# Self-attention score tiles of 8 positions by 16 heads re-cut to 16 positions by 8 heads

## The chip, the cores and the metric

The kernel runs on one core of a Trainium2 chip. The metric is device time in microseconds (us). The core has five engines with an instruction stream each: TensorE (PE in the profile, with its weight loads as PEld), VectorE (DVE), ScalarE (ACT), GpSimd (POOL) and SyncE (SP, which here only issues DMAs). They work in parallel and wait for each other on semaphores; within one engine's stream instructions run in the order in which they were written.

## The reference, cut to what matters

One decoder layer on `x` of 2 batches by 512 positions by 128 features: causal self-attention with 16 heads of 8 dimensions, cross-attention over the sequence and 32 memories, and a mixture of 8 experts; a layer norm closes each. The change lies in the first part:

```
scores = einsum('bhid,bhjd->bhij', q, k)
rel    = einsum('bhid,pd->bhip', q, rel_key)          # 256 relative positions
bias   = take_along_axis(rel, clip(j - i + 255, 0, 255))
logits = where(j <= i, (scores + bias) * scale, -inf)
out    = softmax(logits) @ v
```

The rest of the layer (projections, cross-attention, experts) is the same code in both kernels.

## The kernel before, in words

Self-attention walks through 32 groups, `gg` = 0 to 31: 16 groups (`g`) of 32 query positions for each of 2 batches (`b`). A group has 32 positions by 16 heads = 512 rows of scores, in four tiles of 128 rows; a tile is 8 positions by 16 heads and lies in one of the PSUM banks 0 to 3. The stationary operand of a tile holds q of each (position, head) pair in the 8 feature rows of its head and zeros elsewhere (`build`, POOL), so that one pass over the keys gives the scores of 16 heads. By causality tile t of group g needs n = 32g + 8(t+1) keys. "Group k" below means `gg` = k.

`scores_a` (PE) has two forms. For g below 6 the key pass is one fp32 matmul, and a second fp32 matmul adds the relative positions: its stationary operand `q_pos` holds q of 8 positions by 8 dimensions in rows 0 to 63 and a one-hot pattern in rows 64 to 127, its moving operand `toep` the shifted table of relative positions and, in the lower rows, a triangle of -1e30 (the mask). For g of 6 and more (`LARGE`) every fp32 operand is split into a high and a low fp32r part: three key passes, and two passes for the positions (`pos_high` by `toep_parts`, `pos_low` by `toep_mask`). The parts of the positions are made for each large group by ACT (`pos_halves`, two copies) and DVE (`pos_rest`, a subtraction), those of q by POOL.

A group then goes: DVE takes the row maximum of each tile (`max_a`), ACT the exponential with the row sum (`exp_a`), DVE the reciprocal (`recip_a`), POOL the normalisation (`normalise_a`); PE transposes the probabilities in chunks of 128 keys (`transposes_a`, four 128x128 transposes into bank 4 or 5 in turn), DVE and ACT copy the transposed chunk of bank 4 and 5 to SBUF, PE multiplies with v in four 32-column tiles (`pv_a`), and DVE picks each head's dimensions out of the product (`take_out`). A group has 1 chunk for g up to 3, 2 for g = 4 to 7, 3 for 8 to 11, 4 for 12 to 15.

The order is written out by hand. In loop `gg` PE issues the scores of group gg+1 tile by tile, between them the transposes of group gg, and then `pv_a` of group gg-1. A score tile waits for the exponential of the same tile of the group before, since each bank holds one tile. `q_pos` is loaded from a DRAM copy of q by SP, two buffers of 4 groups each, well ahead of use but for the first. At groups 1, 2, 4, 6, 8 stands the projection of the second batch in between, at 9, 11, 13 some weight transposes, from 17 on layer norm and the first projections of cross-attention.

Of the kernel before, what the change touches and what calls it, by code (L numbers as in the profile page):

```python
# [21 lines left out]
F32 = mybir.dt.float32  # L22
# [3 lines left out]
AX = mybir.AxisListType  # L26
# [17 lines left out]
LARGE = [gg for gg in range(2 * G) if gg % G >= FULL]  # L44
# [6 lines left out]

def chunk_at(g, t):

    return t - (GT - chunks(g))
# [55 lines left out]
def decoder_layer(nc, x, ctx, wq, bq, wk, bk, wv, bv, wo, bo, rel, ln_g, ln_b, xwq, xwkv, xwm, xwo, xbo,  # L111
                  wg, we, be, out):
    with ExitStack() as stack:
# [12 lines left out]
        quad_mask = sb("quad_mask", [P, 4])  # L126
        power = sb("power", [P, TT])
# [12 lines left out]
        toep_parts, toep_mask = sb("toep_parts", [P, BAND], F32R), sb("toep_mask", [P, BAND], F32R)  # L140
# [20 lines left out]
        q_heads = [sb(f"q_heads{k}", [P, GI * H]) for k in range(2)]  # L161
        q_split = [[sb(f"q_split_{name}{k}", [P, GI * H], F32R) for k in range(2)] for name in ("high", "low")]
        q_pos = sb("q_pos", [P, 2, P // QI, QI * H])
        pos_high = [sb(f"pos_high{k}", [P, GI * H], F32R) for k in range(2)]
        pos_low = [sb(f"pos_low{k}", [P, GI * H], F32R) for k in range(2)]
# [60 lines left out]
        rel_w, a_toep, v_toep, g_toep = sem("rel_written"), sem("a_toeplitz_high"), sem("v_toeplitz_low"), sem("g_toeplitz_mask")  # L226
        v_zero, g_zero = sem("v_zeroed"), sem("g_zeroed")
        a_half, g_half, a_pos, v_pos = sem("a_high_halves"), sem("g_low_halves"), sem("a_pos_high"), sem("v_pos_low")
# [41 lines left out]
        def _(sp):  # L270
# [15 lines left out]
            sp.dma_start(toep[0:ROWS, :],  # L286
                         bass.AP(rel_scratch, 0, [[1, QI], [REL_COLS, HD], [1, BAND]])).then_inc(ld_toep, 16)
# [45 lines left out]
        def _(pool):  # L333
            def masked(out, base, mult, pattern, op, fill, n):
# [12 lines left out]
            pool.memset(q_pos[ROWS:P], 0.0).then_inc(g_const, 1)  # L347
            masked(q_pos[ROWS:P].rearrange("p k s (i h) -> p (k s) i h", h=H), 0, 1, [[0, 2 * P // QI], [-1, QI], [0, H]],
                   ALU.not_equal, 1.0, 8)
            pool.memset(toep[ROWS:P], 0.0).then_inc(g_const, 1)  # L350
            masked(toep[ROWS:P], REL, 1, [[-1, BAND]], ALU.is_ge, NEG, 10)
            pool.wait_ge(g_const, 11)
# [3 lines left out]
            masked(before[:], -1, -1, [[1, P]], ALU.is_ge, 0.0, 14)  # L356
# [8 lines left out]
            def build(gg):  # L365

                k, b, g = gg % 2, gg // G, gg % G
                if g == 0:
                    pool.wait_ge(a_prep, b * A_PREP + 2)
                if gg >= 2:  # L370
                    pool.wait_ge(pe_sa, GT * (gg - 1))
# [6 lines left out]
                for out, cols in parts:  # L378
                    pool.tensor_tensor(out[:].rearrange("p (i h) -> p i h", h=H), cols.unsqueeze(2).broadcast_to([P, GI, H]),
                                       head_mask[:].unsqueeze(1).broadcast_to([P, GI, H]),  # L380
                                       ALU.mult).then_inc(g_build, 2 // len(parts))

            def future_zero(gg):

                if gg >= 2:
                    pool.wait_ge(pe_tra, (gg - 1) // G * NTR + TR0[(gg - 1) % G])
                first = GI * (gg % G) + QI
                pool.memset(prob_a[gg % 2][:, 0:GT - 1, first:first + GI - QI], 0.0).then_inc(g_zero, 1)
# [1093 lines left out]
```

## Time and profile before

| | us |
|---|---|
| median of 3 runs (lowest to highest) | 544.59 (539.04 to 544.82) |
| the profiled execution | 545.54 |
| its span, first to last instruction | 543.7 |
| first key pass of group 0 / first score of cross-attention | 17.29 / 212.62 |
| PE / DVE / ACT / POOL busy, share of the span | 90% / 74% / 56% / 41% |

The profile is of one execution. Its times are counted from the first instruction. Self-attention's groups take the stretch from 17 to 213 us, and everything behind it is cross-attention and the experts. A busy PE in this profile is not PE at its peak, since the ends of matmuls are modelled and overlap; what PE really needs is read from the distance between the starts of instructions that follow each other without a wait.

### The profile page before, as it was taken

What the parts mean: (1) busy time and instruction counts of PE and PEld (TensorE: products, weight loads), DVE (VectorE), ACT (ScalarE), POOL (GpSimd) and SP (SyncE); (2) the same over time, 40 slices, a digit from 0 to 9 for tenths busy, and PEclk for the clock granted to TensorE, in tenths of its full rate; (3) what the DMA queues carried; (4) which work ended last, traced back from release to release, by engine and by line L of the source; (5) the groups of instructions that cost most, each with busy time, mean ns of one, the idle gap of its engine ahead of it and who ended that gap; (6) DMA issues with size and microseconds to landing.
All of it is one profiled execution on the core that took longest, in us unless ns stands there. A gap on an engine that the chain in (4) does not pass through costs nothing.

```text
span 543.7 us, 13144 instructions
## 1 busy us (share of the span) xinstructions
PE 489.9 (90%) x4639; PEld 406.0 (75%) x4639; DVE 401.8 (74%) x1159; ACT 303.1 (56%) x823; POOL 222.6 (41%) x346
## 2 busy tenths in 40 slices
PE   6799989897988887879999999999999999999892
PEld 3677878776776776668888888888788888888440
DVE  3426888653897776698888889884888889874466
ACT  2336777652767664246657656652566666664152
POOL 8546988636888653131222231221222211211044
PEclk9659999996989999889999999999999999999887
DMA  3400100000020000000000000000000000000001
GB/s 83 105 2 7 25 1 7 2 6 0 7 46 1 1 21 1 2 21 1 21 19 19 21 17 7 21 21 7 15 22 21 19 10 11 1 2 2 1 0 39
DMA packets 25440, 8.62 MB, mean 16 GB/s; under 512 B 11034, under 2 KB 25388, under 8 KB 25388
## 3 DMA queue, kind: packets, MB, share of 16 engines
q1 hardware_dynamic: 24044, 7.63, 5.6%
q8 instruction: 32, 0.52, 0.4%
q10 hardware_dynamic: 1344, 0.30, 0.3%
q14 instruction: 20, 0.16, 0.1%
HBM read 6.87 MB, written 1.06 MB: 15 GB/s over the span
## 4 chain that ended last, share of the span: by engine, by line
PE 56%; DVE 24%; ACT 9%; issue 6%; POOL 2%; DMA 1%; ACTq 0%; DVEq 0%; POOLq 0%
PE bank L685 11%; PE bank L878 9%; PE bank L985 8%; ACT prob_b L561 5%; DVE stat_a L1151 4%; DVE stat_b L1226 4%; PE bank L771 3%; PE bank L808 3%; DVE pos_low L1163 3%; PE bank L863 2%; PE bank L766 2%; PE bank L1078 2%; PE bank L767 2%; ACT prob_a L545 2%; PE bank L982 2%
## 5 line engine op out<-in xcount | busy, mean ns | idle before, releaser
L561 ACT ACTIVATE prob_b<-bank,stat_b 128x544 f32<-128x544 f32 x128 | 91.4, 714 | 106.5 <-DVE stat_b L1226 102.9
L407 POOL TENSOR_SCALAR prob_b<-prob_b,stat_b 128x544 f32<-128x544 f32 x64 | 46.0, 718 | 186.3 <-DVE stat_b L1232 186.3
L545 ACT ACTIVATE prob_a<-bank,stat_a 128x8 f32<-128x8 f32 (+42 forms) x128 | 60.6, 476 | 68.3 <-DVE stat_a L1151 67.6
L1226 DVE TENSOR_REDUCE stat_b<-bank 128x1 f32<-128x544 f32 x128 | 86.7, 719 | 13.3 <-PE bank L878 11.7
L394 POOL TENSOR_SCALAR prob_a<-prob_a,stat_a 128x8 f32<-128x8 f32 (+42 forms) x128 | 60.9, 484 | 56.4 <-DVE stat_a L1156 56.2
L1151 DVE TENSOR_REDUCE stat_a<-bank 128x1 f32<-128x8 f32 (+42 forms) x128 | 52.0, 418 | 34.6 <-PE bank L767 25.8
L685 PE MATMUL bank<-ident,prob_b 128*128 128x128 f32 (+1 forms) x576 | 76.5, 279 | 0.0
L985 PE MATMUL bank<-probT_a,v_pair 128*64 128x128 f32 x1024 | 70.4, 280 | 0.0
L685 PEld LDWEIGHTS bank<-ident,prob_b 128*128 128x128 f32 (+1 forms) x576 | 60.9, 139 | 9.7 <-issue 1.8
L685 PE MATMUL bank<-ident,prob_a 128*128 128x128 f32 (+3 forms) x320 | 49.0, 283 | 13.3 <-ACT outT_b L495 7.2
L985 PEld LDWEIGHTS bank<-probT_a,v_pair 128*64 128x64 f32 x1024 | 55.0, 137 | 7.8 <-issue 0.2
L685 PEld LDWEIGHTS bank<-ident,prob_a 128*128 128x128 f32 (+3 forms) x320 | 36.6, 137 | 17.7 <-ACT outT_b L495 9.1
L878 PE MATMUL bank<-k_high,q_high 64*128 64x272 f32 x256 | 43.6, 337 | 5.9 <-ACT prob_b L561 5.1
L495 ACT ACTIVATE probT_a<-bank 128x512 f32<-128x512 f32 (+1 forms) x80 | 47.4, 593 | 1.1 <-PE bank L685 0.8
L1327 DVE COPY probT_a<-bank 128x512 f32<-128x512 f32 x64 | 43.2, 675 | 0.2 <-PE bank L685 0.2
L1236 DVE TENSOR_SCALAR prob_b<-prob_b,stat_b 128x544 f32<-128x544 f32 x64 | 32.2, 504 | 9.6 <-DVE stat_b L1232 0.5
L878 PEld LDWEIGHTS bank<-k_high,q_high 64*128 64x128 f32 x256 | 23.9, 184 | 18.8 <-ACT prob_b L561 10.1
L495 ACT ACTIVATE outT_b<-bank 128x128 f32<-128x128 f32 (+3 forms) x88 | 32.3, 367 | 9.4 <-PE bank L985 7.1
L878 PE MATMUL bank<-k_high,q_low 64*128 64x272 f32 x256 | 37.0, 285 | 0.0
L878 PE MATMUL bank<-k_low,q_high 64*128 64x272 f32 x256 | 36.9, 285 | 0.0
L1163 DVE TENSOR_TENSOR pos_low<-q_pos,pos_high 64x512 fp32r<-64x512 f32 x20 | 23.4, 1168 | 13.4 <-ACT pos_high L495 13.3
L771 PE MATMUL bank<-kT_high,q_split_high 128*128 128x200 f32 (+19 forms) x80 | 31.2, 390 | 1.2 <-ACT prob_a L545 1.0
(190 smaller groups left out, 1075.4 us busy)
## 6 DMA issues: line engine op xcount, KB each, us to landing
w_pair<-in_L_xattn_Wkv SPq DMA_DIRECT2D x32, 64.0 KB, 2.0
w_pair<-in_L_xattn_Wq SPq DMA_DIRECT2D x16, 64.0 KB, 1.9
w_pair<-in_L_xattn_Wm SPq DMA_DIRECT2D x16, 64.0 KB, 2.0
q_pos<-q_scratch SPq DMA_DIRECT2D x60, 8.0 KB
q_scratch<-outT_b SPq DMA_DIRECT2D x2, 256.0 KB, 2.3
xwo_sb<-in_L_xattn_Wo SPq DMA_DIRECT2D x1, 512.0 KB
we_sb<-in_L_ffn_W SPq DMA_DIRECT2D x1, 512.0 KB
out_x<-prob_a SPq DMA_DIRECT2D x2, 256.0 KB, 2.3
```

What stands on the lines that cost most here:

```text
L394: pool.tensor_scalar(row, row, stat_a[:, 2, gg % 2, t:t + 1], 1.0, ALU.mult, ALU.mult).then_inc(g_na, 1)
L407: pool.tensor_scalar(row, row, stat_b[:, 2, 0:1], 1.0, ALU.mult, ALU.mult).then_inc(g_nb, 1)
L495: act.activation(out, in_, ACT.Copy).then_inc(done, 1)
L545: act.activation(prob_a[gg % 2][:, t, 0:n], bank[:, t, 0:n], ACT.Exp, bias=stat_a[:, 0, gg % 2, t:t + 1], scale=1.0, accum_out=stat_a[:, 1 ...
L561: act.activation(prob_b[i][:, h, :].rearrange("p (c n) -> p c n", c=2), bank[:, 2 * h:2 * h + 2, 0:KH], ACT.Exp, bias=stat_b[:, 0, h:h + 1 ...
L685: return pe.transpose(out, in_, ident[0:k, 0:k])
L771: pe.matmul(bank[:, t, 0:n], q_split[q][k][:, rows], keys[b][:, 0:n], start=(m == 0), stop=False, skip_group_check=True)
L878: last = pe.matmul(bank[:, 2 * h + c, 0:KH], q[k][OWN[h], it * P:(it + 1) * P], keys[k][OWN[h], KEYS_FROM[h] + c * KH:KEYS_FROM[h] + (c + ...
L985: last = pe.matmul(bank[OWN[h], 6, 0:P], v_pair[k][:, c, OWN[h]], probT_b[it % 2][h][:, c, :], start=False, stop=(c == T - 1), tile_positi ...
L1151: dve.tensor_reduce(stat_a[:, 0, gg % 2, t:t + 1], bank[:, t, 0:GI * (gg % G) + QI * (t + 1)], AX.X, ALU.max, negate=True).then_inc(v_maxa, 1)
L1226: dve.tensor_reduce(stat_b[:, 0, h:h + 1], bank[:, 2 * h:2 * h + 2, 0:KH], AX.XY, ALU.max, negate=True).then_inc(v_maxb, 1)
L1327: dve.tensor_copy(probT_b[it % 2][0], bank[:, 4, :].rearrange("p (c n) -> p c n", n=P)).then_inc(v_evb, 1)
```

## The change

A score tile becomes 16 positions by 8 heads. Heads 0 to 7 lie in the feature rows 0 to 63, heads 8 to 15 in rows 64 to 127; tile 2·ph + half holds positions 16·ph to 16·ph+15 of the group and the heads of that half. So a key pass uses only 64 rows of the array, and the passes of the two halves are issued one behind the other on its two row halves, into two banks. All four tiles of a group now cover n = 32(g+1) keys. The relative positions are fp32 matmuls for all groups, with a 64-row by 64-column quarter of the array each (8 positions, 8 heads), eight in a group; `q_pos` and `toep` carry the same table in both row halves. The triangle is a bf16 matmul of a one-hot pattern (`hot`) by `tri` (32 or 16 columns). The fp32r parts of positions and table are gone (`pos_halves` on ACT, `pos_rest` on DVE, the set-up copies), and so is the clearing of unwritten probabilities (`future_zero` on POOL). `build` writes half the columns. `recip_a` handles two tiles in one instruction. The load of `q_pos` becomes 128 DMAs of half the size, with runs of 8 heads instead of 16.

The order changes too: PE issues a group's scores in one piece (both phases' key passes and triangles, then all quarter tiles), then the first two chunks' transposes where there are more than two, then `pv_a` of the group before, then the other transposes.

PE, the piece of program in which the scores of group 14 stand (n up to 480; `prob_a` are the probabilities of group 13, `v_sb` the values that those of group 12 meet). Before, from the second tile on:

```order
L771 MATMUL bank<-kT_high,q_split_high 128x464
L771 MATMUL bank<-kT_low,q_split_high 128x464
L771 MATMUL bank<-kT_high,q_split_low 128x464
L773 MATMUL bank<-toep_parts,pos_high 128x264
L775 MATMUL bank<-toep_mask,pos_low 128x264
L685 MATMUL bank<-ident,prob_a 128x128 x4
L771 MATMUL bank<-kT_high,q_split_high 128x472
L771 MATMUL bank<-kT_low,q_split_high 128x472
L771 MATMUL bank<-kT_high,q_split_low 128x472
L773 MATMUL bank<-toep_parts,pos_high 128x264
L775 MATMUL bank<-toep_mask,pos_low 128x264
L685 MATMUL bank<-ident,prob_a 128x128 x4
```

Now, the whole group from the third key pass on:

```order
L729 MATMUL bank<-kT_high,q_split_low 128x480 x2
L733 MATMUL bank<-tri,hot 128x32 x2
L729 MATMUL bank<-kT_high,q_split_high 128x480 x2
L729 MATMUL bank<-kT_low,q_split_high 128x480 x2
L729 MATMUL bank<-kT_high,q_split_low 128x480 x2
L733 MATMUL bank<-tri,hot 128x16 x2
L744 MATMUL bank<-toep,q_pos 64x264 x8
L655 MATMUL bank<-ident,prob_a 128x128 x8
L782 MATMUL bank<-probT_a,v_sb 32x128 x16
L655 MATMUL bank<-ident,prob_a 128x128 x4
L655 MATMUL bank<-ident,prob_a 64x128 x4
```

The transposes no longer stand between the tiles' scores, and the product with v stands between the first two chunks and the others.

DVE in the same loop. `outT_b` is one of the two buffers of transposed probabilities here; line 1301 (1271 now) is the copy of a chunk. Before:

```order
L1163 TENSOR_TENSOR pos_low<-q_pos,pos_high 64x512
L1151 TENSOR_REDUCE stat_a<-bank 128x1 x2
L1242 TENSOR_TENSOR o_masked<-bank,quad_mask 128x128
L1245 TENSOR_REDUCE outT_a<-o_masked 128x32
L1301 COPY outT_b<-bank 128x512
L1156 RECIPROCAL stat_a<-stat_a 128x1
L1151 TENSOR_REDUCE stat_a<-bank 128x1
L1156 RECIPROCAL stat_a<-stat_a 128x1
L1151 TENSOR_REDUCE stat_a<-bank 128x1
L1301 COPY outT_b<-bank 128x512
L1156 RECIPROCAL stat_a<-stat_a 128x1 x2
```

Now:

```order
L1212 TENSOR_TENSOR o_masked<-bank,quad_mask 128x128
L1215 TENSOR_REDUCE outT_a<-o_masked 128x32
L1127 TENSOR_REDUCE stat_a<-bank 128x1 x4
L1133 RECIPROCAL stat_a<-stat_a 128x2
L1271 COPY outT_b<-bank 128x512
L1133 RECIPROCAL stat_a<-stat_a 128x2
L1271 COPY outT_b<-bank 128x512
```

All four maxima now stand ahead of the first copy of a chunk. On ACT the same pairing holds: two exponentials, a copy of a chunk, two exponentials, a copy of a chunk.

The core of the diff:

```diff
@@ load_q_pos
             for i in positions:
-                rows = HD * (QI - 1 - i)
-                eng.dma_start(q_pos[rows:rows + HD, c % 2, :, H * i:H * (i + 1)], spread[i]).then_inc(ld_qpos[b * T + c], 16)
+                for half in range(2):
+                    rows = ROWS * half + HD * (QI - 1 - i)
+                    eng.dma_start(q_pos[rows:rows + HD, c % 2, :, OCT * i:OCT * (i + 1)],
+                                  spread[i][:, :, OCT * half:OCT * (half + 1)]).then_inc(ld_qpos[b * T + c], 16)
@@ gpsimd: build, normalise_a
-                    pool.tensor_tensor(out[:].rearrange("p (i h) -> p i h", h=H), cols.unsqueeze(2).broadcast_to([P, GI, H]),
+                    pool.tensor_tensor(out[:].rearrange("p (i h) -> p i h", h=OCT), cols.unsqueeze(2).broadcast_to([P, GI, OCT]),
...
-                pool.wait_ge(v_rca, GT * gg + t + 1)
-                row = prob_a[gg % 2][:, t, 0:GI * (gg % G) + QI * (t + 1)]
+                pool.wait_ge(v_rca, 2 * gg + t // 2 + 1)
+                row = prob_a[gg % 2][:, t, 0:GI * (gg % G + 1)]
@@ tensor: scores_a
+                n = GI * (g + 1)
+                near = [max(0, GI * g + QI * (s + 1) - BAND) for s in range(GT)]
+                pe.wait_ge(g_build, 2 * (gg + 1))
...
+                for ph in range(2):
+                    if gg > 0:
+                        pe.wait_ge(a_expa, GT * (gg - 1) + 2 * ph + 2)
+                    for m, (q, keys) in enumerate(passes):
+                        for half in range(2):
+                            rows = slice(ROWS * half, ROWS * (half + 1))
+                            pe.matmul(bank[:, 2 * ph + half, 0:n], q[rows, P * ph:P * (ph + 1)], keys[rows, 0:n],
+                                      start=(m == 0), stop=False, skip_group_check=True)
+                    for half in range(2):
+                        rows = slice(ROWS * half, ROWS * (half + 1))
+                        pe.matmul(bank[:, 2 * ph + half, GI * g + 2 * QI * ph:n], hot[rows, :], tri[rows, 0:GI - 2 * QI * ph],
+                                  start=False, stop=False, skip_group_check=True)
+                pe.wait_ge(ld_qpos[gg // T], 2 * 16 * QI)
...
+                for ph in range(2):
+                    for s in range(2):
+                        tile = 2 * ph + s
+                        end = GI * g + QI * (tile + 1)
+                        for half in range(2):
+                            rows = slice(ROWS * half, ROWS * (half + 1))
+                            last = pe.matmul(bank[ROWS * s:ROWS * (s + 1), 2 * ph + half, near[tile]:end],
+                                             q_pos[rows, gg // T % 2, GT * (gg % T) + tile, :],
+                                             toep[rows, BAND - end + near[tile]:BAND], start=False, stop=True,
+                                             tile_position=(ROWS * half, ROWS * s), skip_group_check=True)
+                            if s == 1:
+                                last.then_inc(pe_sa, 1)
@@ tensor: loop over the groups
                 if gg + 1 < NB * G:
-                    scores_a(gg + 1, 0)
...
+                    scores_a(gg + 1)
...
+                n = chunks(gg % G)
+                first = 2 if n > 2 else 0
+                for c in range(first):
+                    transposes_a(gg, c)
                 if gg > 0:
                     for c in range(chunks((gg - 1) % G)):
                         pv_a(gg - 1, c)
+                for c in range(first, n):
+                    transposes_a(gg, c)
@@ vector: loop over the groups (max_a now over n = 32(g+1) columns)
-                if gg + 2 in LARGE:
-                    pos_rest(gg + 2)
+                if gg > 1:
+                    take_out(gg - 2)
                 if gg + 1 < NB * G:
-                    max_a(gg + 1, 0)
+                    for t in range(GT):
+                        max_a(gg + 1, t)
...
+                for half in range(2):
                     if gg + 1 < NB * G:
-                        recip_a(gg + 1, t)
...
+                        recip_a(gg + 1, half)
...
+                    for c in range(2 * half, min(2 * half + 2, chunks(g))):
```

## Rows read from the trace of the kernel before

**Rows 1.** Chain of waits, 98 to 106 us: start, us on the chain, engine and line

```profile
98.00 0.62 ACT pos_high L495
98.65 1.27 DVE pos_low L1163
99.91 1.17 DVE stat_a L1151 x2
101.61 0.60 DVE outT_b L1301
102.27 0.56 DVE stat_a L1151
...
103.60 0.50 ACT outT_b L495
...
104.77 1.15 PE bank L808 x32
```

**Rows 2.** Groups of instructions: shape, count | busy us, mean ns | idle before, releaser

```profile
L1163 DVE TENSOR_TENSOR pos_low<-q_pos,pos_high 64x512 fp32r<-64x512 f32 x20 | 23.4, 1168 | 13.4 <-ACT pos_high L495 13.3
```

**Rows 3.** Timeline, first matmul of groups 1, 5, 9, ... and cross-attention: start, duration

```profile
19.29 0.63 PE L766 MATMUL bank<-kT,q_heads 128*128 128x40 f32 x2
46.32 0.45 PE L766 MATMUL bank<-kT,q_heads 128*128 128x168 f32 x2
65.44 0.38 PE L771 MATMUL bank<-kT_high,q_split_high 128*128 128x296 f32 x1
90.94 0.46 PE L771 MATMUL bank<-kT_high,q_split_high 128*128 128x424 f32 x1
118.55 0.41 PE L766 MATMUL bank<-kT,q_heads 128*128 128x40 f32 x2
139.41 0.55 PE L766 MATMUL bank<-kT,q_heads 128*128 128x168 f32 x2
160.21 0.41 PE L771 MATMUL bank<-kT_high,q_split_high 128*128 128x296 f32 x1
188.47 0.76 PE L771 MATMUL bank<-kT_high,q_split_high 128*128 128x424 f32 x1
212.62 0.40 PE L878 MATMUL bank<-k_high,q_high 64*128 64x272 f32 x2
```

**Rows 4.** Timeline of PE, cross-attention's scores, two heads in two row halves

```profile
356.67 0.29 PE L878 MATMUL bank<-k_low,q_high 64*128 64x272 f32 x2
356.79 0.29 PE L878 MATMUL bank<-k_high,q_low 64*128 64x272 f32 x2
```

**Rows 5.** Timeline of PE, group 20: fp32 position pass, then transposes

```profile
138.11 0.43 PE L767 MATMUL bank<-toep,q_pos 128*128 128x160 f32 x2
138.38 0.60 PE L685 MATMUL bank<-ident,prob_a 128*128 128x128 f32 x4
```

**Rows 6.** Timeline of PE, group 15's product with v, fp32, four column tiles

```profile
120.91 0.81 PEld L808 LDWEIGHTS bank<-outT_b,v_sb 128*32 128x32 f32 x32 [0.21 <-issue]
120.91 1.08 PE L808 MATMUL bank<-outT_b,v_sb 128*32 128x128 f32 x32
```

**Rows 7.** Timeline: an exponential of group 7; group 13's transposes; group 14's last tile

```profile
60.01 0.47 ACT L545 ACTIVATE prob_a<-bank,stat_a 128x256 f32<-128x256 f32 x1
...
101.46 0.46 PEld L685 LDWEIGHTS bank<-ident,prob_a 128*128 128x128 f32 x4
102.77 0.28 PE L775 MATMUL bank<-toep_mask,pos_low 128*128 128x264 f32 x1
103.09 0.66 DVE L1151 TENSOR_REDUCE stat_a<-bank 128x1 f32<-128x480 f32 x1 [0.20 <-PE bank L775]
```

**Rows 8.** Timeline: first q_pos issues on ACT's queue; PE's wait ahead of group 18

```profile
13.52 1.61 ACTq L266 DMA_DIRECT2D q_pos<-q_scratch  x4
...
125.46 0.70 PE L766 MATMUL bank<-kT,q_heads 128*128 128x72 f32 x2 [3.47 <-POOL q_heads L379]
```

**Rows 9.** Stretch 118 to 139 us: length, busy PE, PEld, DVE, ACT, POOL, granted clock, DMA share, GB/s

```profile
118.00:139.00 21.00, 17.52 (x160) 15.35 (x151) 9.30 (x46) 7.28 (x31) 10.96 (x22) 0.76 0.03 4
```

More of the change, by code:

```diff
@@ L43 @@
 FULL = 6
-LARGE = [gg for gg in range(2 * G) if gg % G >= FULL]
+OCT = H // 2
 SCALE_A = HD ** -0.5
@@ L160, in decoder_layer @@
         v_sb = [sb(f"v_sb{b}", [P, T, E]) for b in range(NB)]
[L161 to L165, printed above, removed]
+        q_heads = [sb(f"q_heads{k}", [P, GI * OCT]) for k in range(2)]
+        q_split = [[sb(f"q_split_{name}{k}", [P, GI * OCT], F32R) for k in range(2)] for name in ("high", "low")]
+        q_pos = sb("q_pos", [P, 2, P // QI, QI * OCT])
         prob_all = sb("prob_a", [P, 2, GT * S])
@@ L521, in high_halves @@
                 copy(kT_high[b][:], kT[b][:], a_half)
-            def pos_halves(gg):
-                k, n = gg % 2, LARGE.index(gg)
-                act.wait_ge(ld_qpos[gg // T], 16 * QI)
-                act.wait_ge(pe_sa, GT * (gg - 1))
-                tiles = q_pos[0:ROWS, gg // T % 2, GT * (gg % T):GT * (gg % T + 1), :]
-                for half in range(2):
-                    copy(pos_high[k][half * ROWS:(half + 1) * ROWS].rearrange("p (t n) -> p t n", t=GT), tiles, a_pos)
             def prep_q(b, n):
@@ L599, in _ @@
                     piece(1, 1, Q)
-                if gg + 1 < NB * G:
-                    exp_a(gg + 1, 0)
-                for t in range(GT):
-                    if gg + 1 < NB * G and t < GT - 1:
-                        exp_a(gg + 1, t + 1)
-                    if gg == NB * G - 1 and t < 2:
-                        exp_b(0, t, 0)
-                    c = chunk_at(gg % G, t)
-                    n = gg // G * NTR + TR0[gg % G] + c
-                    if c >= 0 and n % 2 == 1:
-                        rows_n = min(P, GI * (gg % G + 1) - P * c)
-                        act.wait_ge(pe_tra, n + 1)
-                        copy(probT_a[gg % 2][0:rows_n, c, :], bank[0:rows_n, 5, :], a_eva)
+                for half in range(2):
+                    if gg + 1 < NB * G:
+                        exp_a(gg + 1, 2 * half)
+                        exp_a(gg + 1, 2 * half + 1)
+                    else:
+                        exp_b(0, half, 0)
+                    for c in range(2 * half, min(2 * half + 2, chunks(gg % G))):
+                        n = gg // G * NTR + TR0[gg % G] + c
+                        if n % 2 == 1:
+                            rows_n = min(P, GI * (gg % G + 1) - P * c)
+                            act.wait_ge(pe_tra, n + 1)
+                            copy(probT_a[gg % 2][0:rows_n, c, :], bank[0:rows_n, 5, :], a_eva)
             def out_copy(u, p, it):
@@ new lines, in scores_a @@
+                n = GI * (g + 1)
+                near = [max(0, GI * g + QI * (s + 1) - BAND) for s in range(GT)]
+                pe.wait_ge(g_build, 2 * (gg + 1))
+                if g == 0:
+                    pe.wait_ge(v_prep, b * V_PREP + 2)
+                if g == FULL:
+                    pe.wait_ge(g_half, 2 * b + 2)
+                if gg == 0:
+                    pe.wait_ge(g_const, 13)
+                if g < FULL:
+                    passes = ((q_heads[k], kT[b]), )
+                else:
+                    passes = [(q_split[q][k], keys[b]) for q, keys in ((0, kT_high), (0, kT_low), (1, kT_high))]
@@ L895, in _ @@
             pe.wait_ge(a_set, 2)
-            for t in range(GT):
-                scores_a(0, t)
+            scores_a(0)
             for gg in range(NB * G):
@@ L1255, in _ @@
                 max_a(0, t)
-            for t in range(GT):
-                recip_a(0, t)
-            dve.wait_ge(a_toep, 1)
-            dve.tensor_tensor(toep_parts[ROWS:P], toep[0:ROWS], toep_parts[0:ROWS].bitcast(F32), ALU.subtract).then_inc(v_toep, 1)
+            for half in range(2):
+                recip_a(0, half)
             for gg in range(NB * G):
```

164 lines of the change are left out of this document (50 added, 114 removed).

## The prediction, as it was put on record before the changed kernel ran

> **What bounds the kernel now.** Read first where the time lies: self-attention's 32 groups run from 17 to 212.6 us of a 543.7 us span, and only they change. The starts of groups 1, 5, 9 and so on [rows 3] cut the stretch into lengths by the number of transposed chunks: 27.0 us for groups 1 to 4 (first key pass of group 1 to that of group 5), 19.1 for 5 to 8, 25.5 for 9 to 12, 27.6 for 13 to 16, then in the second batch 20.9, 20.8, 28.3, and 24.1 for groups 29 to 31 up to cross-attention.
>
> Then the chain of waits within a group [rows 1]: ACT copies the positions' high part (0.62), DVE subtracts the low part (1.27), and only behind it come the first two maxima (1.17), a copy of a chunk (0.60), a maximum, ACT's copy (0.50), and PE's product with v (1.15). PE is busy almost throughout by its share, but its matmuls appear on this chain in pieces. What ends last in a large group is DVE, and DVE begins late because of the split of the positions. That subtraction stands there 20 times with 1.17 us, 23.4 us in all, and DVE idles 13.3 us ahead of it for ACT [rows 2].
>
> **The change part by part.**
>
> *Gone:* the split of the positions on ACT and DVE (20 large groups, 1.9 us of the chain in rows 1), the clearing on POOL, half of POOL's build. POOL is not on that chain, so its part counts nothing, but for one place (below).
>
> *Key passes.* Two heads' passes over 64 rows start one pair every 0.12 us at 272 columns [rows 4]: 0.113 us is one column per cycle at 2.4 GHz for one of them, so both halves run side by side. A pair costs n/2400 + 0.01 us. Group 14 (n = 480) needs 6 pairs, 1.26 us; the triangles (32 and 16 columns) are put at 0.06 a pair, half of that row. For g below 6 the passes are fp32, and 160 columns take 0.27 us [rows 5], four cycles a column; side by side half of before.
>
> *Positions.* Eight quarter tiles in fp32: 264 columns are 264/160 x 0.27 = 0.445 us. No row shows quarters of the array. The nearest: row halves run side by side [rows 4], and four column tiles do in fp32 [rows 6]: 32 instructions start within 0.80 us (1.08 less the 0.28 that one lasts), 0.2 us for the 8 of a chunk, which is what one 128-column pass takes alone (0.21 by rows 5). So I take four quarters in the time of one: 0.445 us a wave, two waves a group. The other end is all four in turn, 1.78 us a wave; between lies two at a time, 0.89. The two rows say that either kind of neighbour runs freely, hence the low end.
> The Trainium skill (TensorE: Matmul & The Clock Gate, "Measured speedup vs the span model") gives 3.07 for four row tiles, not 4. The trace shows 4 for column tiles (0.2 us for four against 0.21 for one). By that page of the Trainium skill a wave would be 0.58 us, and the gain about 4 us smaller.
>
> *Changes of tile shape.* PE pauses 0.21 us where a stream of other tile sizes begins [rows 6]. A group had two such places (into and out of the product with v); now there are four or five. I take 0.20 each where they lie on the path.
>
> *The order.* All scores appear at the end of the block, 0.21 us behind the last column (the 264-column pass lasts 0.28, of which 0.11 are columns, and DVE starts 0.04 later [rows 7]). Behind the maxima queue DVE's copies; behind the second exponential queues ACT's copy, which waits for the transposes; behind that the other two exponentials, for which the next group's second phase waits.
>
> *Four chunks* (group 14): keys and triangles 1.38, shape 0.20, first wave 0.445, visible 0.21: the first maximum at 2.24. Four maxima at 0.60 (0.585 for 456 and 464 columns, rows 1): 4.64. A reciprocal, 0.1 (DVE goes from 102.21 to 102.27 with one between, rows 1), copy 0.60: 5.34. Now the bank is free for the last two chunks' transposes, 0.46 each [rows 7], and 0.05 for the handover: 6.31. Shape 0.20: the next group begins at 6.5. Groups 13 to 15 with n = 448, 480, 512: 6.3, 6.5, 6.75, plus 0.3 for the memories' transposes; group 16 has 32 columns and four chunks, 4.6. Sum 24.4 against 27.6: **3.2 saved**.
>
> *Three chunks:* where the first chunk's copy is DVE's, the same path with one chunk less: 4.9 (n = 320) and 5.3 (384). Where it is ACT's, the path is the first maximum, two exponentials (0.55 each), the copy 0.50, one chunk, shape: 4.9 (352) and 5.2 (416). The weight transposes at groups 9 and 11 add 0.55 each as they do now. Sum 21.4 against 25.5: **4.1**.
>
> *Two chunks* (n = 256): the block is 0.82 + 0.20 + 2 x 0.43 = 1.88; shape, product with v 0.4, shape: 2.7; two chunks 0.92 and 0.2: 3.8; ACT's copy 0.50, two exponentials at 0.47 [rows 7], 0.1 for the row sum: 5.35; the next second phase starts there, 0.41 into its group: a period of 4.9. By size 4.5, 4.8, 4.9, 5.1, with the second batch's projections in PE's new idle time: 19.3 against 19.1, **0.2 lost**. The split is gone, but the copy queued between exponentials takes its place.
>
> *One chunk:* groups 2 to 4 save 2.4, mostly since half the fp32 passes are left where the clock is low. The first positions wait for 16 DMAs: four issues on ACT's queue took 1.61 us [rows 8], eight take 3.2, so group 0 is up to 1.6 late; DVE and ACT then have the smaller groups 0 and 1 to make it up, since group 2 waits for POOL's halves of q and k. I put this at zero, at worst 1.6. Later loads lie four groups ahead, 13 us or more against 16 issues at 0.4.
>
> *Second batch:* groups 17 to 20 save 1.5 (group 18 waits 3.47 us for POOL [rows 8], whose build is 0.5 shorter; group 18's own passes run at the low clock); 21 to 24 save 0.9, as layer norm lengthened them before; 25 to 28 save 4.1, 29 to 31 save 2.5, as in the first batch with the projections added on PE.
>
> The sum: 2.4 - 0.2 + 4.1 + 3.2 + 1.5 + 0.9 + 4.1 + 2.5 = 18.5 us. The profiled execution took 545.5 us, 0.95 above the median of three (544.6), so 545.5 - 18.5 = **527 us**.
>
> **The rivals.**
>
> 1. *Quarters don't run four at a time (slower).* Nothing in the trace runs in a 64 by 64 tile. Two at a time (0.89 a wave): the first maximum 0.445 later in large groups, the whole block 0.9 later where PE sets the path: about 0.2 x 8 + 0.8 x 8 + 0.6 x 8 + 0.45 x 7 = 16 us, the total 543. All in turn (1.78): 0.8 x 8 + 2.3 x 8 + 2.7 x 8 + 1.75 x 7 = 59 us, the total 527 + 59 = **586**, slower by 40. It decides from a wave of about 0.95 us on. Against it: rows 4 and 6. Chance 7% for two, 5% for four in turn.
>
> 2. *The clock.* PE now idles more: in two-chunk groups some 1.3 us of 4.9. After the 3.47 us wait ahead of group 18 the granted clock was 0.76 over 118 to 139 us [rows 9] of the full 2.4 GHz on average, so part of it at 1.2. If it stays low through the two-chunk groups as well, their PE work (3.6 us of the period) becomes 7.2 and sets the period, 2.3 us more in each of 8: 18 us, the total 545, no change. For: less work per group to raise the clock again. Against: no new wait is as long as the two that are there now. Chance 9%, half of it only half as bad (536).
> The Trainium skill (TensorE: Matmul & The Clock Gate, part 1) holds the low clock for the default, which activity releases; the 0.76 behind the long wait agrees.
>
> 3. *More than worked out.* If the copies and exponentials interleave better than in my strict order, the two- and three-chunk groups lose another 0.5 to 0.8 us each, 8 to 12 us: 516. For: I chained the latencies. Against: each link is a wait in program order. Chance 5%.
>
> **How the numbers follow.** The forecast has 74%: 527, within 516 to 538 by the shape changes (one more or less on the path of 30 groups, 6 us), the waves and the start. To the range belong rival 1 with two at a time and most of rival 2 and 3: 515 to 543; all-in-turn and the low clock at its worst stay out. Below 1% (5.4 us) a measurement of this kernel can't tell a change. Faster: 74 + 4 (clock, half) + 5 = 83%. Same: two at a time and the worst clock, 7 + 4 = 11%. Slower: 6%.
>
> **What would show it.** No copy of high parts on ACT and no subtraction on DVE. Key passes in pairs 0.2 us apart at 480 columns; eight quarter tiles within 0.9 us (1.8 or 3.6 in rival 1). Group 14's period near 6.5, with DVE's copy of the first chunk ending last ahead of the last transposes; two-chunk groups near 4.9, with ACT waiting for the transposes between its second and third exponential. Groups 9 to 16 together 7 us shorter, 5 to 8 no shorter. Granted clock 1.00 from 65 to 110 us. Cross-attention keeps its time. I am wrong if a wave is long, if the clock falls where it is full now, or if another wait keeps the periods of groups 9 to 15 above 6.5 us.

## The result, and the profile after

The changed kernel takes **525.12 us** (median of 4 runs, 523.71 to 527.72) against 543.77 for the kernel before beside it: a ratio of 0.968, 95% interval 0.962 to 0.974. 527 was forecast. The profiled execution took 524.26 us, span 522.5, where that of before took 545.54: 21.3 us less, against a sum of 18.5. By stretches, from first key pass to first key pass as in [rows 3] (us):

| groups | before | saving forecast | after | saved | before, second profile |
|---|---|---|---|---|---|
| 1 to 4 | 27.03 | 2.4 | 19.38 | 7.65 | 20.98 |
| 5 to 8 | 19.12 | -0.2 | 18.78 | 0.34 | 19.41 |
| 9 to 12 | 25.50 | 4.1 | 21.61 | 3.89 | 24.38 |
| 13 to 16 | 27.61 | 3.2 | 24.02 | 3.59 | 27.61 |
| 17 to 20 | 20.86 | 1.5 | 17.43 | 3.43 | 19.77 |
| 21 to 24 | 20.80 | 0.9 | 19.90 | 0.90 | 20.80 |
| 25 to 28 | 28.26 | 4.1 | 28.51 | -0.25 | 28.26 |
| 29 to 31 | 24.15 | 2.5 | 22.61 | 1.54 | 24.13 |

The last column is another execution of the kernel before (first experiment). Two terms are far off, in opposite directions: groups 1 to 4 and groups 25 to 28.

Timeline of the changed kernel, group 14 (the stretch that answers to rows 1 and 7). Columns: start, us, engine, line, operation; in brackets the idle time before and what ended it:

```profile
85.76 0.54 PE L729 MATMUL bank<-kT_high,q_split_high 64*128 64x480 f32 x2
86.09 0.44 PE L729 MATMUL bank<-kT_low,q_split_high 64*128 64x480 f32 x2
86.30 0.44 PE L729 MATMUL bank<-kT_high,q_split_low 64*128 64x480 f32 x2
...
87.46 1.12 PE L744 MATMUL bank<-toep,q_pos 64*64 64x264 f32 x16
88.19 2.35 DVE L1127 TENSOR_REDUCE stat_a<-bank 128x1 f32<-128x480 f32 x4 [1.36 <-PE bank L744]
88.51 1.09 PE L655 MATMUL bank<-ident,prob_a 128*128 128x128 f32 x8
...
90.53 0.67 DVE L1271 COPY outT_b<-bank 128x512 f32<-128x512 f32 x1
91.25 1.09 PE L655 MATMUL bank<-ident,prob_a 128*128 128x128 f32 x8 [0.51 <-DVE outT_b L1271]
```

Key pairs start 0.21 us apart. All eight quarter tiles and the change of shape behind them take 1.05 us (87.46 to 88.51), the first maximum starts 2.43 us into the group (2.24 forecast), the copy on DVE ends last ahead of the last transposes, and the next group starts at 92.28, a period of 6.52 (6.5 forecast). No copy of high parts and no subtraction is left.

Two chunks in the changed kernel, timeline of ACT (exponentials of group 23, between them the copy of a chunk of group 22) and PE (second phase of group 24):

```profile
134.99 0.47 ACT L521 ACTIVATE prob_a<-bank,stat_a 128x256 f32<-128x256 f32 x1
...
135.82 0.59 ACT L479 ACTIVATE probT_a<-bank 96x512 f32<-96x512 f32 x1 [0.28 <-PE bank L655]
136.31 0.46 ACT L521 ACTIVATE prob_a<-bank,stat_a 128x256 f32<-128x256 f32 x1
...
137.37 0.40 PE L729 MATMUL bank<-kT_high,q_split_high 64*128 64x288 f32 x2 [0.96 <-ACT prob_a L521]
```

The copy waits for its transposes between the second and third exponential, as forecast, and PE's second phase then waits 0.96 us.

Where the forecast failed, groups 25 to 28 of the changed kernel, timeline of DVE and PE:

```profile
142.41 1.85 DVE L1149 TENSOR_SCALAR x1n<-x,moments,rstd 128x128 f32<-128x128 f32 x4
...
144.83 1.67 DVE L1127 TENSOR_REDUCE stat_a<-bank 128x1 f32<-128x320 f32 x4
...
147.31 0.61 PE L655 MATMUL bank<-ident,prob_a 128*32 128x128 f32 x4 [1.58 <-DVE probT_a L1271]
...
160.30 0.68 DVE L1175 SCALAR_TENSOR_TENSOR q_low<-bank,q_high 128x512 fp32r<-128x512 f32 x1
...
161.12 0.38 PE L821 MATMUL bank<-ctxT,w_pair 128*128 128x32 f32 x2 [1.65 <-DVE q_low L1175]
```

Layer norm's four rows stand ahead of the maxima of group 25, `q_low` behind the copies of loop 26; PE waits 1.58 and 1.65 us for DVE. Behind the second wait the granted clock was 0.50 in 162 to 164 us, so part of the loss is clock.

### The profile page after: what moved, and what is told of

Same layout as the page of the kernel before. It is cut to its first block, busy times and chain, and to the rows that moved or that the text cites. A ratio compares the mean times of both kernels' runs of the same rounds, so it can differ in the third digit from the quotient of the medians.

```text
span 522.5 us, 13774 instructions
## 1 busy us (share of the span) xinstructions
PE 462.8 (89%) x5023; PEld 359.4 (69%) x5023; DVE 373.4 (71%) x1075; ACT 274.8 (53%) x781; POOL 180.4 (35%) x313
## 4 chain that ended last, share of the span: by engine, by line
PE 58%; DVE 18%; ACT 11%; issue 7%; POOL 2%; DMA 1%; ACTq 1%; DVEq 0%; SPq 0%; POOLq 0%
PE bank L655 14%; PE bank L852 9%; PE bank L958 8%; PE bank L729 6%; ACT prob_a L521 5%; ACT prob_b L537 5%; DVE stat_b L1196 4%; PE bank L744 4%; DVE stat_a L1127 4%; PE bank L837 2%; PE bank L1051 2%; PE bank L782 2%; PE bank L955 2%; PE bank L928 1%; PE bank L997 1%
## 5 line engine op out<-in xcount | busy, mean ns | idle before, releaser
L521 ACT ACTIVATE prob_a<-bank,stat_a 128x32 f32<-128x32 f32 (+15 forms) x128 | 61.0, 485 | 73.9 <-DVE stat_a L1127 73.9
L388 POOL TENSOR_SCALAR prob_a<-prob_a,stat_a 128x32 f32<-128x32 f32 (+15 forms) x128 | 61.2, 492 | 73.0 <-DVE stat_a L1133 72.9
L1127 DVE TENSOR_REDUCE stat_a<-bank 128x1 f32<-128x32 f32 (+15 forms) x128 | 47.4, 432 | 34.3 <-PE bank L744 34.1
L655 PE MATMUL bank<-ident,prob_a 128*128 128x128 f32 (+3 forms) x320 | 46.4, 285 | 8.3 <-DVE probT_a L1271 5.4
L655 PEld LDWEIGHTS bank<-ident,prob_a 128*128 128x128 f32 (+3 forms) x320 | 33.3, 133 | 22.2 <-issue 8.7
L852 PEld LDWEIGHTS bank<-k_high,q_high 64*128 64x128 f32 x256 | 23.9, 184 | 18.8 <-ACT prob_b L537 10.4
L1133 DVE RECIPROCAL stat_a<-stat_a 128x2 f32<-128x2 f32 x64 | 10.5, 163 | 32.6 <-ACT prob_a L521 32.0
L744 PE MATMUL bank<-toep,q_pos 64*64 64x264 f32 (+18 forms) x512 | 30.7, 356 | 1.4 <-DMA q_pos<-q_scratch 1.4
```

The source lines that it names most:

```text
L388: pool.tensor_scalar(row, row, stat_a[:, 2, gg % 2, t:t + 1], 1.0, ALU.mult, ALU.mult).then_inc(g_na, 1)
L521: act.activation(prob_a[gg % 2][:, t, 0:n], bank[:, t, 0:n], ACT.Exp, bias=stat_a[:, 0, gg % 2, t:t + 1], scale=1.0, accum_out=stat_a[:, 1 ...
L655: return pe.transpose(out, in_, ident[0:k, 0:k])
L744: last = pe.matmul(bank[ROWS * s:ROWS * (s + 1), 2 * ph + half, near[tile]:end], q_pos[rows, gg // T % 2, GT * (gg % T) + tile, :], toep[r ...
L852: last = pe.matmul(bank[:, 2 * h + c, 0:KH], q[k][OWN[h], it * P:(it + 1) * P], keys[k][OWN[h], KEYS_FROM[h] + c * KH:KEYS_FROM[h] + (c + ...
L1127: dve.tensor_reduce(stat_a[:, 0, gg % 2, t:t + 1], bank[:, t, 0:GI * (gg % G + 1)], AX.X, ALU.max, negate=True).then_inc(v_maxa, 1)
```

## The experiments

**1. The kernel before, once more.** 

> The kernel before, profiled once more, for the granted clock of groups 1 to 4. If the low clock there belongs to the old tiling, the stretch from 27.5 to 46 us shows 0.55 to 0.65 again, and groups 1 to 4 take 26 to 28 us. If it was one execution's chance, the stretch shows 0.75 or more and groups 1 to 4 take 23 us or less; then some 4 of the 7.65 us that they gained were not the change's.

538.93 us; groups 1 to 4 took 20.98. The stretch of groups 2 to 5, columns as in rows 9 (the granted clock is the third figure from the end), in the first profile of before:

```profile
27.50:46.00 18.50, 18.21 (x96) 14.27 (x97) 5.91 (x29) 6.84 (x27) 8.78 (x24) 0.59 0.04 6
```

In the second profile of before:

```profile
27.50:46.00 18.50, 18.46 (x142) 15.17 (x142) 9.31 (x41) 11.43 (x40) 11.30 (x26) 0.91 0.04 6
```

And groups 2 to 4 in the changed kernel:

```profile
27.00:39.00 12.00, 11.78 (x132) 7.83 (x130) 4.95 (x22) 5.56 (x24) 5.62 (x15) 0.79 0.24 55
```

The same program took 6.05 us less for these groups in an execution whose clock rose earlier behind group 2, which leaves 1.6 of the 7.65 us to the change. Of the 47 executions of the kernel before that ran beside the experiments, 11 took 539.1 to 540.9 us at a mean granted clock of 0.959 to 0.967, and 36 took 541.8 to 547.4 at 0.943 to 0.961. Only two executions of it have a profile, so it is likely, but not shown, that the late rise is what parts these two sets and is the usual case. Of eight of the changed kernel, five took 523.7 to 524.3 (0.965 to 0.968), the others 526.0, 527.7 and 532.4 (0.957, 0.956 and 0.950). Lower set against lower set the change is worth 15 to 17 us; the rest of the 18.6 between the medians would then come from the lower set being more frequent behind the change. Why it is more frequent is not shown.

**2. The split put back.** 

> The changed kernel with the split of the positions put back on ACT (two copies) and DVE (one subtraction) for the 20 large groups, at its old places and with PE waiting for it; nothing uses the parts. First theory (the split was what ended last in a large group, and its removal carries the gain): 12 to 20 us slower than the change. Rival (the gain is PE's, whose passes take half the columns; DVE now idles 0.7 to 1.8 us ahead of its maxima, and the 1.17 us fit in there): 0 to 4 us slower.

The calls that come back (what they do and the waits are left out):

```diff
+                if gg + 2 in LARGE:
+                    pos_halves(gg + 2)      # ACT, two copies 64x512
+                if gg + 2 in LARGE:
+                    pos_rest(gg + 2)        # DVE, one subtraction 64x512
```

537.89 us, 12.8 above the change. By the total the first theory; by place the rival. Groups 5 to 16, which hold all large groups of the first batch and ran at the full clock, took 67.6 instead of 64.4, 3.2 more. The other 9.6 us lie in the other groups, for the most part where the granted clock was lower: groups 1 to 4 have no split and still took 22.67 (0.56 at 27 to 42 us), 21 to 24 took 25.03 (0.80 at 128 to 153). But all eight executions (533.0 to 542.2 us, mean clock 0.929 to 0.956) were slower than every one of the change, so the low clock may itself come with the split; by what path is not shown. Timeline, group 14 with the split back:

```profile
92.75 1.27 ACT L482 ACTIVATE pos_high<-q_pos 64x512 fp32r<-64x512 f32 x2
...
93.40 0.68 DVE L1156 TENSOR_TENSOR pos_low<-q_pos,pos_high 64x512 fp32r<-64x512 f32 x1 [0.70 <-ACT pos_high L482]
93.42 1.15 POOL L383 TENSOR_TENSOR q_split_high<-qT_high,oct_mask 128x256 fp32r<-128x256 f32 x1
...
94.58 2.35 DVE L1143 TENSOR_REDUCE stat_a<-bank 128x1 f32<-128x480 f32 x4
```

The subtraction ends at 94.08, take_out follows, and the first maximum starts 2.42 us into the group (first key pass 92.16), as without it (2.43): in this group the split lies beside PE's key passes.

**3. Key passes over all rows.** 

> The changed kernel with every key pass over all 128 rows, so that the two passes of a pair can't run side by side; a score is then the sum of two heads' and not the layer's. POOL, ACT and DVE have the same work. Six more pass lengths in a large group, 6 x n/2400 us, 0.56 at n = 224 to 1.28 at 512, 18 us over 20 groups, and 4 to 6 us in the 12 small groups. Theory that PE sets the periods now: 15 to 24 us slower than the change, about the time before. Rival (DVE's maxima and ACT's exponentials set them): under 8 us slower.

```diff
-                            rows = slice(ROWS * half, ROWS * (half + 1))
+                            rows = slice(0, P)
```

551.8 us, ratio 1.018 (1.012 to 1.024) to before: 26.7 above the change (15 to 24 expected), slower than the old kernel by 1 to 2%. Groups 9 to 16 took 54.4 instead of 45.6. Group 14, timeline of PE:

```profile
96.81 0.70 PE L729 MATMUL bank<-kT_high,q_split_high 128*128 128x480 f32 x2
97.36 0.59 PE L729 MATMUL bank<-kT_low,q_split_high 128*128 128x480 f32 x2
97.79 0.60 PE L729 MATMUL bank<-kT_high,q_split_low 128*128 128x480 f32 x2
98.32 0.19 PE L733 MATMUL bank<-tri,hot 64*128 64x32 bf16 x2
```

A pair now takes 0.43 to 0.55 instead of 0.21, and all of it appears in the period: group 14 took 7.88 instead of 6.51. So the passes side by side carry the gain; without them nothing of it is left. This doesn't show that PE's columns alone set the period of the changed kernel. The key passes stand at the head of a group's chain, so whatever waits for the scores comes later too, and in the changed group 14 PE itself waits 0.51 us for DVE's copy.

**4. The old tiles without a split.** 

> The kernel before, with the positions of the large groups as one fp32 pass from q_pos and toep, as its small groups have it: no split on ACT and DVE, the old tiles of 8 positions by 16 heads. PE does 0.44 us a tile where it did 0.22, 0.9 us more in a large group. First theory (the split ends last): 8 to 16 us faster than before, since 1.9 us of the chain go and PE's addition lies partly in waits. Rival (PE is what counts): between 3 us faster and 15 us slower than before.

```diff
-                pe.matmul(bank[:, t, near:n], pos_high[k][:, rows], toep_parts[:, band], ...)
-                pe.matmul(bank[:, t, near:n], pos_low[k][:, rows], toep_mask[:, band], ...)
+                pe.matmul(bank[:, t, near:n], q_pos[:, gg // T % 2, GT * (gg % T) + t, :], toep[:, band], ...)
```

546.23 us, ratio 1.005 (1.002 to 1.008), within the rival's range. Groups 9 to 16 took 53.89 where the two profiles of before have 53.11 and 51.98. The edit does two things at once: ACT and DVE lose the split, PE gets more fp32 columns. That the second took back what the first gave is the likely reading; the sixth experiment parts them.

**5. The changed kernel, once more.** 

> The changed kernel again, as the yardstick for the others of this call, and profiled once more for the clock. 523 to 528 us. If the low clock ahead of group 4 and behind group 17 comes and goes by chance in this kernel too, groups 1 to 4 or 17 to 20 differ by 1 us or more from the first profile (19.4 and 17.4), and groups 5 to 16 agree within 0.5 us.

524.28 us; groups 1 to 4 18.87, all others within 0.02 us of the first profile, and the low stretches lie where they lay. Three executions took 523.8 to 524.3, a fourth 532.43 at a mean clock of 0.950. So the two profiles agree, but the kernel isn't free of the clock's chance.

**6. The old kernel, split only once.** 

> The kernel before with PE unchanged, but the positions split only for the first two large groups on ACT and DVE; the other 18 reuse those parts, so scores are not the layer's. First theory (in the old order the split ended last and held the maxima back): 8 to 16 us faster than before. Rival (PE's columns set the old period, the split lay beside them, as it does when put back into the change): under 3 us faster.

538.78 us against 545.55 beside it, ratio 0.989 (0.985 to 0.993): about 6 us, between the theories. Groups 9 to 16 took 50.45 where the second profile of before has 51.99; groups 25 to 28 26.08 where it has 28.26; 29 to 31 24.14, as there. Groups 13 to 16 gained 0.35 (27.26 for 27.61). So even in the old order the split held little back in the four-chunk groups. The reason can be read on PE in the first profile of before, group 14:

```profile
98.71 0.37 PE L771 MATMUL bank<-kT_low,q_split_high 128*128 128x456 f32 x1
98.92 0.38 PE L771 MATMUL bank<-kT_high,q_split_low 128*128 128x456 f32 x1
99.13 0.28 PE L773 MATMUL bank<-toep_parts,pos_high 128*128 128x264 f32 x1
99.25 0.28 PE L775 MATMUL bank<-toep_mask,pos_low 128*128 128x264 f32 x1
99.37 0.37 PE L771 MATMUL bank<-kT_high,q_split_high 128*128 128x464 f32 x1
...
104.14 0.62 PE L685 MATMUL bank<-ident,prob_a 128*64 128x128 f32 x4 [0.65 <-ACT outT_b L495]
```

The starts follow each other by 0.21 and 0.12 us, the passes' own columns, through the very time in which the chain of waits showed ACT's copy and DVE's subtraction. PE had one wait of 0.65 us in the group.

**7. Exponentials first.** 

> The changed kernel with ACT's copy of a chunk behind all four exponentials in groups of one and two chunks. Theory (ahead of the second phase's key passes PE waits 0.9 to 1.0 us for the third and fourth exponential, which stand behind that copy): that wait goes in six of eight groups, 3 to 5 us faster than the change; groups 5 to 8 take 16.5 to 17.5 us. Rival (the wait moves on to the copy, for which the product with v waits): within 1 us.

```diff
-                    for c in range(2 * half, min(2 * half + 2, chunks(gg % G))):
+                    if n_c > 2:
+                        behind = range(2 * half, min(2 * half + 2, n_c))
+                    else:
+                        behind = range(n_c) if half == 1 else ()
+                    for c in behind:
```

519.96 us, 4.3 below the change beside it. Groups 5 to 8 took 16.20 (18.78), 21 to 24 16.59 (19.90): 5.9 us, though in this execution groups 1 to 4 took 22.77, at a granted clock of 0.50 in 27 to 39 us. The same place now:

```profile
134.62 0.47 ACT L521 ACTIVATE prob_a<-bank,stat_a 128x256 f32<-128x256 f32 x1
135.07 0.48 ACT L521 ACTIVATE prob_a<-bank,stat_a 128x256 f32<-128x256 f32 x1
135.52 0.59 ACT L479 ACTIVATE probT_a<-bank 96x512 f32<-96x512 f32 x1
...
135.69 0.40 PE L734 MATMUL bank<-kT_high,q_split_high 64*128 64x288 f32 x2
```

The wait of 0.96 us ahead of PE's second phase is gone, and the periods of these groups show no other in its place.

**8. DVE's side work aside.** 

> The changed kernel with DVE's side work of groups 24 to 30 elsewhere: the layer norm's four rows at the end of loop 24 instead of ahead of the maxima of group 25 (PE's transposes of them behind the scores of group 26), q_low and k_low one loop earlier, while PE computes scores. Theory (they held back the maxima of group 25 by 1.1 us and PE by 1.65 us ahead of group 28, and the clock fell behind that): groups 25 to 28 take 24.5 to 26.5 us instead of 28.5, the whole 2 to 4 us faster than the change. Rival (PE has as much to do there with the projections as the periods show): under 1 us.

```diff
-                if gg == APPLY_1:
-                    ln_apply(1, x1[0], x1n)
+                if gg == PIECES_0[Q]:
+                    piece(0, 0, Q)
                 if gg == PIECES_0[MEM]:
-                    piece(0, 0, Q)
                     piece(0, 0, MEM)
...
+                if gg == APPLY_1:                   # end of the loop
+                    ln_apply(1, x1[0], x1n)
```

Groups 25 to 28 took 24.96, 3.55 less, and 29 to 31 21.17, 1.44 less. Timeline of PE and DVE:

```profile
153.89 1.57 DVE L1149 TENSOR_SCALAR x1n<-x,moments,rstd 128x128 f32<-128x128 f32 x4
...
155.51 0.66 PE L655 MATMUL bank<-ident,x1n 128*128 128x128 f32 x4
...
165.35 0.31 PE L821 MATMUL bank<-ctxT,w_pair 128*128 128x32 f32 x2
```

PE no longer waits for `q_low`, and the granted clock stays at 1.00 from 158 to 170 us. The median stayed at 525.81 all the same: in the profiled execution groups 21 to 24, which the edit doesn't touch, took 2.9 us more at a granted clock of 0.76 in 123 to 144 us, and 13 to 16 1.6 more. Its one execution with a mean clock of 0.964 took 520.61; the change takes 523.7 to 524.3 at 0.965 to 0.968.

**9. The copy between the maxima.** 

> The changed kernel with DVE's copy of the first two chunks, in groups of three and four chunks, behind the second and third maximum instead of behind all four. Theory (in a four-chunk group that copy ends last, PE idles 0.5 to 0.7 us for it ahead of the last transposes): groups 13 to 16 go from 24.0 to 21.5 to 22.8 us, 9 to 12 by under 1 us, the whole 2 to 5 us faster than the change. Rival (the third and fourth exponential, now 0.6 us later, hold back the next group's second phase): no faster.

```diff
                     for t in range(GT):
                         max_a(gg + 1, t)
+                        if early and t in (1, 2):
+                            chunk_copy(t - 1)
```

523.79 us by median, no faster. At its place: groups 13 to 15 took 17.42 instead of 19.48, 9 to 12 20.67 instead of 21.61. Group 14, DVE and PE:

```profile
86.86 1.22 DVE L1127 TENSOR_REDUCE stat_a<-bank 128x1 f32<-128x480 f32 x2 [0.58 <-PE bank L744]
88.00 0.68 DVE L1260 COPY outT_b<-bank 128x512 f32<-128x512 f32 x1
...
89.36 1.09 PE L655 MATMUL bank<-ident,prob_a 128*128 128x128 f32 x8
...
98.89 1.09 PE L655 MATMUL bank<-ident,prob_a 128*128 128x128 f32 x8 [1.17 <-POOL prob_a L388]
```

The copy did end last: PE's wait of 0.51 is gone. 1.0 us is given back in group 16, whose small scores leave nothing to do while POOL normalises group 15 (last row), and 4 us in groups 17 to 24 at a granted clock of 0.50 to 0.84 in 120 to 135 us.

**10. The halves spread.** 

> The changed kernel with the fp32r halves of q and k made one at a time in loops 3, 4, 19 and 20 on ACT and POOL instead of both in loops 1 and 17, so that PE no longer idles 3.25 and 3.63 us for POOL ahead of groups 2 and 18. Theory that these two waits also bring the low clock: the start of group 4 comes 4 to 8 us earlier, groups 17 to 20 take 13 to 15 us instead of 17.4, granted clock 1.00 from group 18 on, the whole 7 to 12 us faster than the change. Rival (the clock falls by itself, and POOL's 1.26 us a half are waited for in the later loops instead): 0 to 4 us faster, with a clock under 0.9 in 121 to 141 us or 27 to 39 us as before.

```diff
-HALVES = (1, 17)
+HALVES = (3, 4, 19, 20)      # one half each, on ACT and POOL in the same loop
```

537.25 us: 12 slower than the change; neither theory had this. ACT, POOL and PE ahead of groups 4 and 5:

```profile
33.13 0.64 ACT L479 ACTIVATE qT_high<-qT 128x512 fp32r<-128x512 f32 x1
...
33.85 1.26 POOL L363 TENSOR_TENSOR qT_low<-qT,qT_high 128x512 fp32r<-128x512 f32 x1 [4.33 <-ACT qT_high L479]
...
35.75 0.54 PE L732 MATMUL bank<-kT,q_heads 64*128 64x160 f32 x4 [3.23 <-POOL q_heads L380]
...
42.38 1.26 POOL L363 TENSOR_TENSOR kT_low<-kT,kT_high 128x512 fp32r<-128x512 f32 x1 [5.28 <-ACT kT_high L479]
...
44.28 1.01 PE L732 MATMUL bank<-kT,q_heads 64*128 64x192 f32 x4 [3.61 <-POOL q_heads L380]
```

POOL works in order: its low half stands ahead of the build that PE needs, and waits for ACT's copy, which stands behind ACT's exponentials. In the change POOL so idles 2.58 us ahead of group 2, before its two subtractions of 1.26 us; spread over two loops, there are two such waits instead of one, of 4.33 and 5.28 us.

**11. Four edits together.** 

> The changed kernel with four edits together: ACT's copy behind the exponentials in groups of up to two chunks, DVE's side work aside, DVE's copy between the maxima, the halves spread. If each takes its own wait, 5.9 + 5 + 3 + 7 us, about 20 us less in self-attention: 503 to 508 us. If they share waits, or the clock falls in a stretch that PE now fills, 510 to 518 us.

520.55 us, above both ranges. Groups 5 to 8, 21 to 24, 25 to 28 and 29 to 31 took 17.6, 18.2, 24.6 and 19.7, but 1 to 4 24.3 and 17 to 20 19.1, for the reason of the tenth.

**12. The low halves a loop later.** 

> The changed kernel with ACT's copy behind the exponentials, DVE's side work aside, DVE's copy between the maxima, and POOL's low halves one each in loops 2, 3, 18 and 19, while ACT's high halves stay in loops 1 and 17: a low half then finds its high half done a loop before, and POOL waits for nothing ahead of the build that PE needs. Theory (the spread halves lost time because POOL, in order, waited 4.3 and 5.3 us for ACT's copy, itself behind the exponentials, ahead of the build): the start of group 4 comes 3 to 6 us earlier than in the change, groups 5 to 8 take 16 to 17.7, 9 to 16 under 44, 25 to 28 under 25.5; in all 505 to 513 us, by what the clock does. Rival (the low half itself, 1.26 us on POOL, is what PE waits for in any loop, or the clock falls somewhere else by as much): 514 to 522 us.

```diff
 HALVES = (1, 17)                       # ACT's high halves, as before
+LOW_HALVES = (2, 3, 18, 19)            # POOL's low halves, one a loop
```

**502.70 us** (five rounds, 500.73 to 508.51), ratio 0.923 (0.918 to 0.929) to before, 22 us below the change and below the 505 to 513 expected. POOL's queue ahead of groups 3 and 4:

```profile
24.30 1.26 POOL L364 TENSOR_TENSOR qT_low<-qT,qT_high 128x512 fp32r<-128x512 f32 x1
25.52 0.62 POOL L381 TENSOR_TENSOR q_heads<-qT,oct_mask 128x256 f32<-128x256 f32 x1
...
28.11 1.27 POOL L364 TENSOR_TENSOR kT_low<-kT,kT_high 128x512 fp32r<-128x512 f32 x1
```

A low half finds its high half done and waits for nothing. Groups 1 to 4 took 15.89, 17 to 20 12.87 (17.43 in the change), 5 to 8 16.20, 21 to 24 16.64, 25 to 28 24.61, 29 to 31 19.66. Groups 9 to 16 missed: 44.92, where under 44 was expected. From 30 us to the end of self-attention the granted clock was 1.00 but for 0.91 in 80 to 100 us, where group 16 has the same wait as in the ninth experiment.

## Why the prediction was right, and where not

- *What bounds the kernel.* "What ends last in a large group is DVE, and DVE begins late because of the split" fell. Full-row passes cost 26.7 us; the split put back cost 3.2 where the clock is equal (12.8 in all), and taken out of the old order it gave about 6. The chain showed DVE, PE's starts in the four-chunk groups showed no gap but one; I had read both and believed the chain. For the groups of two to four chunks in the first batch the sum didn't rest on it: it took the old lengths from [rows 3] and worked out the new periods link by link. What the new order of PE and DVE is worth without the new tiles, no run shows.
- *Key passes and positions.* Held: 0.21 us a pair, four quarters at a time. Eight tiles and the pause were forecast at 0.89 + 0.20 and took 1.05. So rival 1 fell, and with it the only slower case.
  By the factor of 3.07 of the Trainium skill (TensorE: Matmul & The Clock Gate, "Measured speedup vs the span model") an estimate for them is 1.16 + 0.20; the measurement decides for 4 here.
- *Changes of shape.* Put too high. The 0.21 us of [rows 6] is the idle time of the weight loads; PE itself loses about 0.1 (last section). In group 14 the term is small, and other links made up for it: the first maximum came 0.19 later than forecast, the period was right.
- *Four and three chunks in the first batch.* Held: periods 6.52 (6.5), savings 3.6 and 3.9 (3.2 and 4.1), with the copy on DVE ending last, as the ninth experiment shows. Against the second profile of before the three-chunk groups saved 2.8, at the full clock in both; so that one of the two savings is uncertain by 1 us.
- *Two chunks.* Held in the first batch as a sum: 18.8 for 19.3, no gain worth the name, and the copy queued between exponentials is the cause; the seventh experiment takes it away. The single periods didn't hold: 3.35, 5.57, 4.04 and 5.82 us where 4.5 to 5.1 were worked out, with PE's wait of 0.9 us for exponentials in groups 6 and 8 alone.
- *Groups 25 to 28.* Failed: 4.1 forecast, -0.25 measured. The step "as in the first batch with the projections added on PE" left out DVE's side work, which now stands ahead of all four maxima instead of the first. With it aside, 3.3 of the 4.1 appear, part of it as clock that no longer falls.
- *Groups 29 to 31.* 2.5 forecast, 1.5 measured, for the same cause: `q_low` of the next pair; 3.0 with it aside.
- *Groups 1 to 4 and 17 to 20.* 2.4 and 1.5 forecast, 7.65 and 3.4 measured. Against the second profile of before 1.6 and 2.3 are left; the rest goes with the clock. I took the low stretch of one execution for a property of the kernel.
- *Rival 2, the clock.* It did not come in the two-chunk groups of the change (granted clock 1.00 in 39 to 65 and 118 to 139 us), yet the clock moved most totals here.
- *The start.* Group 1 began 0.46 later, between zero and 1.6.

That 527 came so near 525 is luck: about 6 us of clock, which no step forecast, made good the 5 us too many in groups 25 to 31. At like clock the change is worth 15 to 17 us, where 18.5 were forecast.

## What to carry to other kernels

A chain of waits names one path; ask of the engine that is busy beside it whether the starts of its instructions leave a gap, before the gain is written to the chain's engine. When a burst of work replaces alternating pieces, list everything that stands ahead of it on the other engines, loop by loop, not for one model group. And when a total moves by some per cent, compare stretches at equal granted clock: three edits that each saved 3 to 6 us at their place showed 4, none and none in the median.

## What the runs showed of the hardware

- *The clock fell behind waits of PE, but not behind each of them.* In all fourteen profiles it fell to half (1.2 GHz) near 20 us, around the waits of groups 0 and 1. It was full (2.4 GHz) again near 30 us in some and only behind 40 in others, of the same program too; in the kernel before, groups 1 to 4 differ by 6 us for it. It fell again behind the wait ahead of group 18 (3.6 us). Behind one of 1.17 us in group 16 it fell in the last experiment (product with v 1.86 us start to start instead of 1.01) and not in the ninth, where the wait is as long. Where the tenth experiment moved waits to groups 4 and 5, it was 0.51 in 45 to 50 us; where the last took them away, it stayed up there.
- *VectorE and GpSimd held each other up.* The subtraction took 0.68 us in the second experiment, and POOL's build beside it 1.15 instead of 0.62; in the kernel before it took 1.27 [rows 1], from 98.65 on, beside this build on POOL (timeline of the kernel before):

```profile
98.31 1.06 POOL L379 TENSOR_TENSOR q_split_high<-qT_high,head_mask 128x512 fp32r<-128x512 f32 x1
```

```profile
120.71 0.27 PE L685 MATMUL bank<-ident,prob_a 128*32 128x128 f32 x1
120.91 0.32 PE L808 MATMUL bank<-outT_b,v_sb 128*32 128x128 f32 x4
...
88.18 0.40 PE L744 MATMUL bank<-toep,q_pos 64*64 64x264 f32 x4
88.51 0.33 PE L655 MATMUL bank<-ident,prob_a 128*128 128x128 f32 x1
```

  The first two starts lie 0.20 us apart, where transposes follow each other by 0.11. The other two lie 0.33 apart, and a pass of four quarters takes 0.22 of that.
